# Attention with three score banks and two maxima banks of PSUM, output products later, constant casts moved

**Profiler page.** The page is one execution under the profiler, slowest core; times in us unless marked ns, Lnnn a source line. Parts: engine busy times, 40 slices in busy tenths (PEclk is TensorE's granted clock), DMA queues, the critical chain, the costliest instruction groups (busy, mean ns, idle before and its releaser), DMA issues.

```text
span 1464.4 us, 39060 instructions
## 1 busy us (share of the span) xinstructions
PE 1241.4 (85%) x16328; PEld 742.8 (51%) x16328; DVE 1057.6 (72%) x1765; ACT 890.4 (61%) x1456; POOL 404.3 (28%) x277
## 2 busy tenths in 40 slices
PE   5788887899879999998847889888986999999894
PEld 3423332344456777766535333323454767676663
DVE  4578870444789999997567678624267999999947
ACT  2524447634669998995416244574345899999741
POOL 1499940023122222234200000002321322323321
PEclk9779898899889999999969799999997999999997
DMA  5000001110162322321010000000005323232200
GB/s 178 3 2 2 2 1 37 62 54 15 39 120 66 73 66 62 77 62 44 2 58 3 31 2 1 2 1 29 1 15 102 92 61 76 63 77 62 47 1 29
DMA packets 41198, 62.96 MB, mean 43 GB/s; under 512 B 17200, under 2 KB 30256, under 8 KB 40512
## 3 DMA queue, kind: packets, MB, share of 16 engines
q1 hardware_dynamic: 40736, 58.38, 16.5%
q10 hardware_dynamic: 288, 2.10, 0.3%
HBM read 19.68 MB, written 7.01 MB: 18 GB/s over the span
## 4 chain that ended last, share of the span: by engine, by line
PE 46%; DVE 20%; ACT 17%; issue 10%; DVEq 3%; POOL 1%; DMA 1%; SPq 0%; ACTq 0%; POOLq 0%
DVE region L1206 6%; PE PS L1622 5%; ACT L1028 4%; PE PS L1734 4%; PE PS L1686 4%; PE PS L1746 4%; DVE region L1387 3%; DVE S L1402 3%; PE PS L1862 3%; PE PS L1634 3%; PE PS L1910 2%; PE PS L1664 2%; PE PS L1877 2%; PE PS L1916 2%; PE PS L1986 2%
## 5 line engine op out<-in xcount | busy, mean ns | idle before, releaser
L790 POOL TENSOR_TENSOR region<-region 128x1024 f32<-128x1024 f32 x64 | 155.6, 2431 | 437.5 <-DVE region L1390 437.5
L890 ACT ACTIVATE region<-PS 128x512 f32<-128x512 f32 x288 | 164.9, 597 | 135.3 <-PE PS L1686 90.7
L1206 DVE TENSOR_REDUCE region<-PS 128x1 f32<-128x512 f32 (+3 forms) x304 | 180.0, 651 | 69.1 <-PE PS L1637 34.8
L1877 PE MATMUL PS<-region 64*64 64x64 f32 x4096 | 138.0, 222 | 0.0
L1877 PEld LDWEIGHTS PS<-region 64*64 64x64 f32 x4096 | 129.2, 135 | 11.2 <-issue 11.2
L1634 PE MATMUL PS<-region 96*128 96x512 bf16 (+3 forms) x384 | 115.7, 354 | 22.4 <-DVE region L1206 18.0
L1686 PE MATMUL PS<-region 99*128 99x512 bf16 x288 | 113.2, 414 | 24.1 <-ACT region L890 23.2
L745 POOL TENSOR_TENSOR coef<-var,power 128x4 f32<-128x4 f32 (+2 forms) x16 | 16.2, 1011 | 369.5 <-DVEq L1124 369.5
L1862 PE MATMUL PS<-ident,region 128*128 128x128 f32 x512 | 91.4, 305 | 21.9 <-POOL region L790 15.3
L1020 ACT COPY region<-PS 128x512 f32<-128x512 f32 x128 | 74.7, 583 | 47.3 <-PE PS L1862 46.9
L1862 PEld LDWEIGHTS PS<-ident,region 128*128 128x128 f32 x512 | 58.6, 151 | 68.3 <-ACT region L1020 39.3
(11 more groups left out here) (247 smaller groups left out, 2662.9 us busy)
## 6 DMA issues: line engine op xcount, KB each, us to landing
region<-region SPq DMA_DIRECT2D x256, 128.0 KB, 2.4
region<-parts_scratch SPq DMA_DIRECT2D x72, 32.0 KB
X<-in_L_attn_x_dram SPq DMA_DIRECT2D x2, 1024.0 KB, 5.8
region<-in_L_ffn_factors_dram SPq DMA_DIRECT2D x2, 1024.0 KB, 6.6
out_dram<-X SPq DMA_DIRECT2D x4, 512.0 KB, 2.9
region<-parts_scratch SPq DMA_DIRECT2D x112, 16.0 KB
parts_scratch<-region SPq DMA_DIRECT2D x2, 768.0 KB, 3.3
w_in_s<-in_L_attn_W_in_dram SPq DMA_DIRECT2D x1, 1216.0 KB, 7.7
```

The source lines that it names most:

```text
L790: nc.gpsimd.tensor_tensor(PB1[:, r], PB1[:, r], PB2, ALU.add).then_inc(s_bb, 1)
L890: nc.scalar.activation(PB[:, u % (2 * G0), :], PS[:, 2 + u % 2, :], ACT.Exp).then_inc(s_p, 1)
L1206: nc.vector.reduce_max(MB[:, h:h + nh, k0 // 4], src, AX).then_inc(s_smu, 1)
L1877: last = mm(PS[q, 2 + half, (i % 4) * P + 64 * c:(i % 4) * P + 64 * c + 64], PB1[q, r, t], PC1[q, r, t], start=True, stop=True, tile_posit ...
```

**Timings so far.**

| | us |
|---|---|
| median of 3 runs (lowest to highest) | 1463.19 (1462.69 to 1469.15) |
| the profiled execution | 1466.23 |
| its span in the trace | 1464.4 |
| PE busy | 1241.4 (85%) |
| DVE busy | 1057.6 (72%) |
| ACT busy | 890.4 (61%) |
| POOL busy | 404.3 (28%) |

**Reference program.**

```python
q = (x @ wq).reshape(B, T, 16, 16)          # 16 heads
k = (x @ wk).reshape(B, T, 4, 16)           # 4 groups, repeated over 4 heads each
v = (x @ wv).reshape(B, T, 4, 16)
...                                         # rotary embedding of q and k
scores = jnp.einsum('bhqd,bhkd->bhqk', q, k) * scale
p_g = jax.nn.softmax(jnp.where(causal, scores, neg), axis=-1)
p_l = jax.nn.softmax(jnp.where(local, scores, neg), axis=-1)
out = 0.5 * (jnp.einsum('bhqk,bhkd->bhqd', p_g, v) + jnp.einsum('bhqk,bhkd->bhqd', p_l, v))
return out.transpose(0, 2, 1, 3).reshape(B, T, C) @ wo
```

**Change tried.** The maxima get two banks (0, 1), the score units three (2, 3, 5). In the last two tiles, which have no maxima, the score units also use banks 0 and 1 (in the last tile of the first batch only banks 2, 3 and 0, while banks 1 and 5 take turns for the late transposes). Each unit takes the bank that was used longest ago and waits for the exponential of its last user. The output products of the previous four units are issued before the fourth score unit of a group, no longer before the third. The casts of two constants (`NL`, `steps`) and a wait for the turn weights leave the first batch's last attention tile for its feed-forward layer, and their sources get a place in memory of their own.

```diff
--- before.py
+++ after.py
@@ -39,7 +39,9 @@
 QX_BANKS = ((0, 2), (6, 3))
 Q_PARTS = (1, 0, 2)
 K_PARTS = (1, 2, 0)
-MAX_BANKS = (0, 1, 5)
+MAX_BANKS = (0, 1)
+SCORE_BANKS = (2, 3, 5)
+LATE_BANKS = (1, 5)
 X_BANKS = (0, 1, 2, 3, 2, 3, 2, 3)
 
 
@@ -110,6 +112,24 @@
     return plan
 
 
+def score_banks(plan, b, NT):
+
+
+    banks, last, users = [], {}, {}
+    for step in plan:
+        if step[0] != "score":
+            continue
+        ring = SCORE_BANKS
+        if step[1] == NT - 2 or (step[1] == NT - 1 and b > 0):
+            ring = SCORE_BANKS + MAX_BANKS
+        elif step[1] == NT - 1:
+            ring = SCORE_BANKS[:2] + MAX_BANKS[:1]
+        bank = min(ring, key=lambda x: users.get(x, -1))
+        banks.append((bank, users.get(bank, -1)))
+        users[bank] = len(banks) - 1
+    return banks, users
+
+
 def late_slot(step):
 
     _, _, j, g = step
@@ -146,6 +166,7 @@
     plan = attention_plan(NT)
     npieces = sum(s[0] == "max" for s in plan)
     nunits = sum(s[0] == "score" for s in plan)
+    banks = [score_banks(plan, b, NT) for b in range(NB)]
 
     ctx = ExitStack()
     with ctx:
@@ -254,8 +275,6 @@
         arena.used = spare_at
         FE = arena.take(3, 8, P, dt=BF16, parts=PAIRS)
         ones_b = arena.take(T, dt=BF16)
-        steps_f = arena.take(T)[0:112]
-        heads_f = arena.take(2)
         assert arena.used <= attention_used
 
         arena.used = attention_used
@@ -327,6 +346,8 @@
         whole = arena.take(2, P, dt=BF16)
         ones_r = arena.take(512, dt=BF16)
         loop_used = arena.used
+        steps_f = arena.take(T)[0:112]
+        heads_f = sbl("heads_f", [P, 2])[:]
         arena.used = small_at
         masks_f = arena.take(2 * P + H0 * WIN)
         bb = arena.take(2, 2, NS, parts=PAIRS)
@@ -827,18 +848,9 @@
             def late_constants(n):
 
                 act.wait_ge(s_wtp, n + 1)
-                src = PS[:, MAX_BANKS[n % 3], :]
+                src = PS[:, LATE_BANKS[n % 2], :]
                 if n == 0:
                     nc.scalar.copy(rows[:], src[:, 0:4 * PAIRS].rearrange("p (k r) -> p k r", k=4)).then_inc(s_wtc, 1)
-                    act.wait_ge(s_kw, 16 * NCONST)
-                    act.wait_ge(s_zero, 2)
-                    nc.scalar.copy(NL[96:128].rearrange("p (r h) s -> p r h s", h=2),
-                                   heads_f[96:128].unsqueeze(1).unsqueeze(3).to_broadcast([32, PAIRS, 2, Q]))
-                    for r in range(2):
-                        last = nc.scalar.copy(steps[0:112, r], steps_f)
-                    last.then_inc(s_kc, 1)
-                    act.drain()
-                    act.wait_ge(s_fz, 13 * 16)
                 else:
                     u = n - 1
                     if n == 8:
@@ -887,7 +899,7 @@
                         act.wait_ge(s_st, b * nunits + u + 1)
 
                         act.wait_ge(s_pv, b * nunits + max(u - 2 * G0 + 1, 0))
-                        nc.scalar.activation(PB[:, u % (2 * G0), :], PS[:, 2 + u % 2, :], ACT.Exp).then_inc(s_p, 1)
+                        nc.scalar.activation(PB[:, u % (2 * G0), :], PS[:, banks[b][0][u][0], :], ACT.Exp).then_inc(s_p, 1)
                         if b == 0 and i == NT - 1 and late_slot(step) is not None:
                             late_constants(late_slot(step))
                         u += 1
@@ -922,6 +934,8 @@
                     act.drain()
                     nc.scalar.mul(rate[64:128], rate[64:128], -1.0).then_inc(s_na, 1)
                 transposed_input(b, 1, 0, 4)
+                if b == 0:
+                    act.wait_ge(s_fz, 13 * 16)
                 for half in range(2):
                     for k in range(HK + 1):
                         u = half * HK + k
@@ -940,8 +954,14 @@
                             transposed_input(b, 1, k - 1, k + 1)
                     if b == 0 and half == 1:
 
-                        act.wait_ge(s_fz, 13 * 16)
                         nc.scalar.mul(NFZ, FZ, -1.0).then_inc(s_nz, 1)
+                        act.wait_ge(s_kw, 16 * NCONST)
+                        act.wait_ge(s_zero, 2)
+                        nc.scalar.copy(NL[96:128].rearrange("p (r h) s -> p r h s", h=2),
+                                       heads_f[96:128].unsqueeze(1).unsqueeze(3).to_broadcast([32, PAIRS, 2, Q]))
+                        for r in range(2):
+                            last = nc.scalar.copy(steps[0:112, r], steps_f)
+                        last.then_inc(s_kc, 1)
                     for c in range(KC):
                         act.wait_ge(s_yf, b * 4 + half * 2 + c + 1)
 
@@ -1202,7 +1222,7 @@
                     if kind == "max":
                         _, _, h, nh, k0, nk = step
                         dve.wait_ge(s_sm, b * npieces + p + 1)
-                        src = PS[:, MAX_BANKS[p % 3], 0:nh * nk * P].rearrange("p (h k) -> p h k", h=nh)
+                        src = PS[:, MAX_BANKS[p % 2], 0:nh * nk * P].rearrange("p (h k) -> p h k", h=nh)
                         nc.vector.reduce_max(MB[:, h:h + nh, k0 // 4], src, AX).then_inc(s_smu, 1)
                         p += 1
                     elif kind == "local1":
@@ -1524,14 +1544,17 @@
 
                 if n == 0:
                     pe.wait_ge(s_smu, npieces)
+                    pe.wait_ge(s_p, banks[0][1][LATE_BANKS[0]] + 1)
                     pe.wait_ge(s_ex, 1)
                     for k in range(4):
-                        last = tr(PS[:, MAX_BANKS[0], k * PAIRS:(k + 1) * PAIRS], ex[:, k].rearrange("r h f i -> r (h f i)"), ident[0:PAIRS, 0:PAIRS])
+                        last = tr(PS[:, LATE_BANKS[0], k * PAIRS:(k + 1) * PAIRS], ex[:, k].rearrange("r h f i -> r (h f i)"), ident[0:PAIRS, 0:PAIRS])
                     last.then_inc(s_wtp, 1)
                     return
                 pe.wait_ge(s_wq, 1)
-                if n >= 3:
-                    pe.wait_ge(s_wtc, n - 2)
+                if n == 1:
+                    pe.wait_ge(s_p, banks[0][1][LATE_BANKS[1]] + 1)
+                if n >= 2:
+                    pe.wait_ge(s_wtc, n - 1)
                 u = n - 1
                 for q in range(4):
                     if u < 4:
@@ -1540,7 +1563,7 @@
                     else:
                         h, k = (u - 4) * 2 + q // 2, q % 2
                         src = TW[:, 1, k * HID + h * P:k * HID + (h + 1) * P]
-                    last = tr(PS[:, MAX_BANKS[n % 3], q * P:(q + 1) * P], src, ident[:])
+                    last = tr(PS[:, LATE_BANKS[n % 2], q * P:(q + 1) * P], src, ident[:])
                 last.then_inc(s_wtp, 1)
 
             def transpose_input(b, block, lo=0, hi=NT):
@@ -1626,8 +1649,8 @@
                     kind, i = step[:2]
                     if kind == "max":
                         _, _, h, nh, k0, nk = step
-                        pe.wait_ge(s_smu, b * npieces + max(p - 2, 0))
-                        bank = PS[:, MAX_BANKS[p % 3], :]
+                        pe.wait_ge(s_smu, b * npieces + max(p - 1, 0))
+                        bank = PS[:, MAX_BANKS[p % 2], :]
                         for q in range(nh):
                             o = bank[:, q * nk * P:(q + 1) * nk * P]
                             diag = k0 + nk == i + 1
@@ -1679,10 +1702,14 @@
                         if j == 0 and g == 0:
 
                             pe.wait_ge(s_mr, (b * NT + i + 1) * 48)
-                        if g == 2 and u > G0:
+                        if g == 3 and u > G0:
                             out_products(u // G0 - 1)
-                        pe.wait_ge(s_p, b * nunits + max(u - 1, 0))
-                        o = PS[:, 2 + u % 2, :]
+                        bank, user = banks[b][0][u]
+                        if user >= 0:
+                            pe.wait_ge(s_p, b * nunits + user + 1)
+                        elif bank in MAX_BANKS:
+                            pe.wait_ge(s_smu, (b + 1) * npieces)
+                        o = PS[:, bank, :]
                         last = mm(o, KT[:, g, j * P:(j + 1) * P], QT[:, g * HPG:(g + 1) * HPG, i * P:(i + 1) * P],
                                   start=True, stop=j != i)
                         if j == i:
```

**Predicted.** In the last two tiles nothing was near full: two score banks left ACT idle between groups; DVE was the fuller engine in tiles 1 to 5. 1463.2 - 17 - 5.6 + 2 gave about 1442 us, range 1428 to 1455.

**After the run.** New time over old: 1.0094, so slower.

The changed kernel takes 1477.16 us (median of 4 runs, 1475.86 to 1483.08) against 1462.94 us of the kernel before (4 runs, 1459.33 to 1469.15): ratio 1.0094, 95% interval 1.0053 to 1.0135. It is slower by about 14 us; 1442 us had been forecast.

The account below looks back on a forecast made before the run.

Parts of the forecast that it names:

- a net loss of 2 us on the two batches: Tiles 1 to 5: DVE starved sooner with two maxima banks, PE held up less by ACT; net loss 2 us.
- The prediction's own warning sign: Second batch's window: DVE the fuller engine, 63.6 us of maxima with only 14.3 us of waits for PE.
- The strongest other side: Lost maxima bank adds over 40 us of DVE starvation in both batches: about 1480 us; slower given 0.03.
- Its other half: Last tiles, in the case for about 1480 us: they give back only half of the 23 us.
- 17 us from the score ring: Last two tiles, both batches: up to five score banks and later products let ACT run nearly without gaps, 17 us together.
- 5.6 us from the casts: First batch's attention: two casts, 3.60 and 1.99 us, stop ACT and the score ring; moving them gains 5.6 us.
- a forecast of 9: Last two tiles, each batch, a little less in the first: some 41 us against 50, a gain of 9 us.

**Why the prediction was wrong.**

The prediction was 1442 us, faster; the measured time is 1477 us, slower. One of its terms failed, the one for tiles 1 to 5: 2 us of loss was forecast, 31.9 us was measured.

**Main cause.** The change takes one of three PSUM banks from the row maxima, and the maxima are a handover from TensorE (PE) to VectorE (DVE), the two fullest engines. With that bank taken away alone, nothing given for it (two maxima banks, two score banks, products at their old place), the kernel took 1481.3 us against 1440.1 us with three maxima banks: 41 us. With the bank given back to the maxima in the changed kernel it took 1446.6 us against 1477.2 us. No other part of the change is that large. The slower clock described below is a part of these 41 us, about 12 by an estimate.

**The step that failed: "a net loss of 2 us on the two batches" in tiles 1 to 5.** In the two traces these tiles took 134.7 and 122.1 us before, 144.2 and 144.5 us after, a loss of 31.9 us; the stretch with the first maxima lost 4.7 us more. The prediction saw that DVE would run dry sooner with two banks and that PE would wait less for ACT with three score banks, and took the two for about equal, with no working for the 2 us. They aren't. PE's wait for ACT before score matmuls, over the whole kernel, was 23.2 us, last two tiles included, so there was little for a third score bank to remove; the wait fell to 0.5 us, and the bank measured by itself (two maxima banks with two or three score banks, 1481.3 and 1471.8 us) is worth about 9.5 us. In a part of tile 4 that both these kernels ran at full clock it is worth nothing (20.13 and 20.15 us). PE's wait for DVE before maxima matmuls rose from 18.0 to 49.6 us, and DVE's idle time ahead of its maxima from 69.1 to 96.1 us.

The mechanism, as far as the timelines show it, is in the order of PE's stream; no run changed the length of a block alone, so this part is argued. A piece of maxima, one bank, takes DVE 0.65 us. PE must keep DVE fed through blocks that make no maxima: output products of 1.07 us, a projection of 1.08 us. Three banks hold up to 1.95 us of work (3 x 0.65), which covers one such block; two hold 1.3 us less what the first has already used when the block begins, and after the two blocks, which the change put side by side, DVE stood idle for 1.77 us in one such place. The blocks needn't be side by side: with the products at their old place one maxima bank fewer raised DVE's idle time in 20 score units of tile 5 from 1.7 to 8.8 us and PE's wait for DVE from 2.0 to 3.7 us. In the other direction PE can be only one piece ahead, so it waits for the reduction of the piece before last with its whole stream behind it, scores included. The prediction's own warning sign was the small idle time of DVE ahead of its maxima, 14.3 us in tiles 3 to 7 of the second batch: it took that as little to lose. It was what the third bank bought; after the change the same 106 pieces had 28.6 us. It also called DVE the fuller engine there. In tiles 1 to 5 of the second batch PE was fuller, 108.2 of 122.1 us against DVE's 94.9, so there was little room to make up a wait of PE.

**The strongest other side had the right mechanism and the wrong weight.** It named DVE's starvation, more than 40 us of it, and gave slower 3 times in 100. Its price for the bank, over 40 us, matches the 41 us of the bank alone, but that is luck in part: some of the 41 us went through the clock, which it didn't name, and in the trace DVE's idle time grew by 27 us. Its other half, last tiles that give back only half of their gain, didn't happen. Nor does its sum come out: 1463.2 + 40 less half of 23 is about 1492 us, not 1480, so that 1480 lies near the measured 1477 is luck. The weight was too small because the small idle time of DVE was read as little to lose.

**The last two tiles: right in direction, and a little undersized.** Predicted were 17 us from the score ring and 5.6 us from the casts, 22.6 in all; the stretches went from 59.8 and 49.2 us to 43.5 and 39.6, 26.0 us. The second batch, which has no casts, gave 9.7 us for a forecast of 9. What the casts gave was not measured apart from the rest. With only the wider ring of the last tiles and the moved casts kept, the kernel took 1440.1 us against 1464.0 us; the last two tiles gave 19.2 of the 23.0 us between the two profiled executions.

**The place of the output products** was counted only as part of the last tiles' gain. Moved one unit later it helps the last two tiles by 7.3 us over both batches and costs tiles 1 to 5 10.1 us, with three maxima banks. In time, the later place came out 6.5 us slower with three maxima banks and 5.4 us slower with two; the intervals of each pair's ratios to before overlap, so the sign is likely and not settled.

The Trainium skill, "Perfetto Trace Analysis", section "Matmuls", advises to rotate independent matmul groups through different PSUM banks, so that DVE or ACT empties one while the next is filled. Both rings here do that. The runs agree for the maxima, where one bank more was worth 41 us; for the scores it was worth about 9.5 us, and nothing in the part of tile 4 at full clock.

**What to carry to other kernels.**

When a buffer moves from one ring to another, price both sides by experiment. A first guess, which these traces fit but no run tested by itself, is the longest block in the producer's stream that feeds neither: a ring should hold the consumer's work for that long. A small idle time of a full consumer isn't spare room, it can be what the present depth buys. Where stages differ, give the banks by stage: the wide score ring in the tiles without maxima, with the moved casts, gave 24 us, and one bank taken from the maxima in the other tiles cost more than that. Compare stretches of the same work at the same granted clock before calling the clock a cause or ruling it out.

**What the runs showed of the hardware.**

TensorE's granted clock differed by about a tenth between stretches with the same matmuls: in the second batch's tiles 1 to 5 it was 0.99 before and 0.90 after. Busy time isn't a fixed measure of work: it was 108.2 us in the one and 123.4 us in the other, and the mean score matmul lasted 392 and 430 ns. Nor does the clock follow the idle time alone. The first batch's tiles 1 to 5 had 17.5 us without a matmul at 0.91 before the change, and 22.3 us at 0.93 with two maxima banks, three score banks and the output products at their old place.

Matmuls put into waits aren't free even when nobody reads them: at a clock of 1.00 the same 20 score units took 29.9 us without them and 31.7 us with them.
